# A Mamba mixer and a quantised FFN on one core: the step order of four engines written anew

**Profiler page.** How to read it: one execution, slowest core, us unless ns; L and a number is a source line. 1 busy time by engine, 2 the same in 40 slices (tenths; PEclk the granted TensorE clock), 3 DMA queues, 4 the chain that set the end, 5 groups by cost and what they waited for, 6 DMA issues and landing times.

```text
span 229.6 us, 2849 instructions
## 1 busy us (share of the span) xinstructions
PE 193.3 (84%) x886; PEld 146.0 (64%) x886; DVE 189.1 (82%) x266; ACT 175.3 (76%) x269; POOL 144.9 (63%) x142
## 2 busy tenths in 40 slices
PE   3298989989999999999999999939999965892472
PEld 2076668768777898786867877828865753341351
DVE  0985897989999999986999979799999658746861
ACT  2164969988970898897959989996988955779751
POOL 0040037834772976601969099999599998968871
PEclk9999999999999999999999999997999999599569
DMA  6639930004040005410000204300000000100011
GB/s 186 227 85 383 421 144 6 0 0 166 26 178 0 0 0 174 139 58 0 3 0 3 93 6 150 121 0 0 0 0 0 3 0 0 47 23 1 24 46 49
DMA packets 7135, 15.85 MB, mean 69 GB/s; under 512 B 904, under 2 KB 4432, under 8 KB 6992
## 3 DMA queue, kind: packets, MB, share of 16 engines
q1 hardware_dynamic: 6528, 14.90, 18.4%
q10 hardware_dynamic: 592, 0.77, 1.2%
HBM read 14.56 MB, written 1.11 MB: 68 GB/s over the span
## 4 chain that ended last, share of the span: by engine, by line
PE 27%; DVE 21%; POOL 19%; ACT 19%; issue 10%; DMA 1%; POOLq 0%; DVEq 0%; ACTq 0%
POOL st L753 9%; DVE st L909 8%; PE ps L490 6%; ACT dA L613 6%; PE ps L474 6%; PE ps L405 4%; ACT L707 3%; PE ps L527 2%; POOL sm L780 2%; POOL w_raw L789 2%; ACT L689 2%; ACT siluz L689 2%; DVE diagB L894 2%; PE ps L424 1%; DVE sp_mask L856 1%
## 5 line engine op out<-in xcount | busy, mean ns | idle before, releaser
L753 POOL TENSOR_TENSOR st<-st,bc 128x1024 f32<-128x1024 f32 x32 | 75.7, 2374 | 42.7 <-DVE st L909 42.4
L909 DVE TENSOR_TENSOR_SCAN st<-dA,ps 128x1024 f32<-128x1024 f32 x32 | 72.4, 2275 | 3.0 <-PE ps L474 1.6
L474 PE MATMUL ps<-diagB,dtuT 128*128 128x256 f32 x256 | 62.5, 390 | 1.5 <-DVE dtuT L902 0.6
L490 PE MATMUL ps<-st,id_f 128*128 128x256 f32 x256 | 59.7, 381 | 2.3 <-POOL st L753 2.3
L474 PEld LDWEIGHTS ps<-diagB,dtuT 128*128 128x128 f32 x256 | 48.0, 194 | 11.7 <-issue 3.3
L490 PEld LDWEIGHTS ps<-st,id_f 128*128 128x128 f32 x256 | 48.0, 190 | 10.1 <-POOL st L753 3.9
L613 ACT ACTIVATE dA<-dt,negA 128x255 f32<-128x255 f32 x128 | 53.0, 495 | 0.1
L894 DVE TENSOR_TENSOR diagB<-id_f,ps 128x1024 f32<-128x1024 f32 x16 | 18.8, 1202 | 1.5 <-PE ps L424 1.5
L789 POOL TENSOR_TENSOR w_raw<-w_raw,rows_sb 128x1024 f32<-128x1024 f32 x6 | 14.1, 2354 | 7.2 <-DVE w_raw L1002 7.2
L527 PE MATMUL ps<-rows_sb,diag 128*128 128x512 f32 x32 | 17.2, 662 | 0.4 <-ACT w_raw L646 0.4
L984 DVE BATCH_NORM_STATS2 stats<-w_raw 128x6 f32<-128x512 f32 x16 | 10.3, 683 | 6.0 <-ACT w_raw L650 6.0
(11 more groups left out here) (120 smaller groups left out, 295.2 us busy)
## 6 DMA issues: line engine op xcount, KB each, us to landing
bc<-spread SPq DMA_DIRECT2D x16, 512.0 KB, 3.6
rows_sb<-rows SPq DMA_DIRECT2D x1, 1664.0 KB, 14.3
x_nat<-x SPq DMA_DIRECT2D x2, 512.0 KB, 7.3
w_raw<-w1T SPq DMA_DIRECT2D x1, 1024.0 KB, 9.0
w_raw<-w2T SPq DMA_DIRECT2D x1, 1024.0 KB, 11.0
out<-res SPq DMA_DIRECT2D x8, 128.0 KB, 1.7
taps_sb<-taps ACTq DMA_DIRECT2D x1, 512.0 KB, 4.9
ctx_sb<-ctxT SPq DMA_DIRECT2D x1, 384.0 KB, 5.5
```

The lines of the kernel that those rows point to most:

```text
L474: mm = nc.tensor.matmul(o[:, i:i + 2, t, :], dtuT[:, b % 2, h, t, :], diagB[:, b % 2, t, n:n + 2, :], start=True, stop=True)
L490: mm = nc.tensor.matmul(yacc, id_f[:, :], st[:, k % ST_RING, i * L:(i + 1) * L], start=False, stop=ng == GROUPS - 1 and i == SG - 1)
L753: tt(s, s, bc[:, ng].rearrange("p s l -> p (s l)"), ALU.mult).then_inc(prod_done, 1)
L909: nc.vector.tensor_tensor_scan(st[:, k % ST_RING, :], dA[:, k % DA_RING, :], slot(k), 0.0, ALU.mult, ALU.add).then_inc(scanned, 1)
```

**Old kernel.**

| quantity | value |
|---|---|
| median of 3 runs (lowest to highest) | 230.39 us (228.88 to 230.66) |
| profiled execution: its own time / span in the profile | 231.39 us / 229.6 us |
| mean granted TensorE clock | 0.955 |
| busy TensorE / VectorE / ScalarE / GpSimd | 193.3 / 189.1 / 175.3 / 144.9 us |
| scans on VectorE (L909) | 32 x 2275 ns |
| C products on GpSimd (L753) | 32 x 2374 ns |
| decays on ScalarE (L613) | 128 x 495 ns |
| table loads at L707 / L646 / L650 | 10 / 8 / 8, 1283 ns each |
| first scan starts / last scan starts | 26.1 / 179.9 us |

**Computes.**

```python
u  = silu(conv1d(in_proj @ ctx) + conv_b)
dt_low, Bm, Cm = split(x_proj @ u)
dt = softplus(dt_proj @ dt_low + dt_proj_b)
for t in range(256):                      # selective scan
    state = state * exp(dt[t] * A) + (dt[t] * u[t]) * Bm[t]
    y[t]  = (state * Cm[t]).sum(over the 16 states)
x = x + swap((y + D * u) * silu(layernorm(x)))
h = silu(bitlinear158(layernorm(x), w1, b1))     # RMS norm, int8-like rounding, ternary weights
h = layer_norm(gelu(h)) * ln_g + ln_b
x = x + bitlinear158(h, w2, b2)
```

**Patch.** Only the four tables are written anew. Each `work` step keeps its instructions and waits; each engine runs the same steps in another order. Slots are counted from 0 in each table. The exponential's table load is written where a step needs it, so the number of loads on ScalarE follows from the order. The whole ScalarE table, and the beginnings and ends of the others:

```diff
 VECTOR_AT = (
-    "spread_b:1 spread_b:2",
-    "spread_b:3 dt_half:1",
+    "spread_b:1 spread_b:2 spread_b:3 dt_half:1",
+    "",
     "dt_neg:1",
     "",
     "dt_mask:1 dt_sum:1",
-    "gate:0",
-    "dt_neg:2 x1:0",
-    "spread_b:4 spread_b:5",
-    "spread_b:6",
-    "spread_b:7 gate:1 dt_mask:2 dt_sum:2",
...
+    "",
+    "gate:0 x1:0",
+    "",
+    "spread_b:4 dt_neg:2 spread_b:5 spread_b:6",
+    "spread_b:7 gate:1 dt_mask:2",
+    "x1:1",
+    "dt_sum:2 wmean:0 ln1:0",
...
-    "bn2:4 scales2:2 amax2:3 gate:6",
-    "scales2:3",
-    "bn2:5 gain:4 x1:6 gate:7 x1:7 ln1:3 res:0 quant1:3 res:1 amax2:4 scales2:4 gain:5 amax2:5 res:2 "
-    "bn2:6 scales2:5 gain:6 res:3 amax2:6 bn2:7 scales2:6 gain:7 quant2:6 res:4 amax2:7 scales2:7 res:5 "
-    "quant2:7 res:6 res:7",
+    "amax2:2",
+    "gate:6 scales2:2",
+    "amax2:3 bn2:4 x1:6 bn2:5 scales2:3 gate:7 x1:7 ln1:3 res:0 quant1:3 res:1 gain:4 amax2:4 gain:5 "
+    "res:2 bn2:6 amax2:5 res:3 scales2:4 gain:6 scales2:5 amax2:6 bn2:7 gain:7 scales2:6 amax2:7 "
+    "scales2:7 quant2:6 res:4 quant2:7 res:5 res:6 res:7",
 )
 SCALAR_AT = (
-    "silu_u:1",
-    "",
-    "copy_xd:1 sum_weights:0",
+    "silu_u:1 silu_z:0",
+    "copy_xd:1",
     "dt_bias:1",
-    "copy_half:1",
-    "dt_exp:1 silu_u:2",
-    "silu_z:0 copy_xd:2 silu_z:1",
-    "copy_du:1 dt_bias:2 silu_z:2 dt_exp:2",
-    "",
-    "",
-    "",
-    "",
-    "",
-    "copy_du:2 sum_weights:1",
-    "",
-    "",
-    "",
-    "scale_weights:0",
+    "",
+    "silu_u:2 dt_exp:1",
+    "copy_half:1 sum_weights:0",
+    "copy_xd:2 copy_du:1",
+    "",
+    "",
+    "",
+    "dt_bias:2 dt_exp:2",
+    "",
+    "",
+    "sum_weights:1",
+    "",
+    "",
+    "silu_z:1 copy_du:2 scale_weights:0 silu_z:2 silu_z:3",
     "",
     "silu_u:3",
-    "scale_weights:1 copy_xd:3 silu_z:3",
-    "dt_bias:3 copy_q1:0 dt_exp:3",
-    "silu:0 gelu:0",
-    "norm:0 silu:1 gelu:1 copy_du:3",
-    "copy_q1:1",
-    "",
-    "silu:2 square:0 norm:1 gelu:2 silu:3",
-    "",
-    "scale2:0 square:1 gelu:3",
-    "scale2:1 copy_q2:0 norm:2",
-    "norm:3 copy_q2:1",
-    "copy_q1:2 square:2 silu:4 gelu:4 square:3 scale2:2",
-    "silu:5 scale2:3 gelu:5 norm:4 square:4 copy_q2:2 norm:5 copy_q2:3 copy_q1:3 scale2:4 silu:6 gelu:6 "
-    "square:5 silu:7 scale2:5 gelu:7 square:6 copy_q2:4 scale2:6 copy_q2:5 square:7 copy_q2:6 scale2:7 "
-    "copy_q2:7",
+    "",
+    "",
+    "scale_weights:1 copy_xd:3",
+    "dt_bias:3 dt_exp:3",
+    "copy_q1:0 silu:0 gelu:0 silu:1 norm:0 gelu:1 copy_du:3",
+    "norm:1 copy_q1:1 square:0",
+    "silu:2",
+    "",
+    "",
+    "gelu:2 square:1 scale2:0 silu:3 gelu:3 scale2:1",
+    "norm:2",
+    "copy_q2:0 copy_q2:1 copy_q1:2 square:2 norm:3",
+    "",
+    "silu:4 gelu:4 square:3 silu:5 scale2:2 gelu:5 scale2:3 norm:4 copy_q2:2 copy_q2:3 norm:5 copy_q1:3 "
+    "silu:6 gelu:6 square:4 silu:7 square:5 scale2:4 gelu:7 scale2:5 square:6 copy_q2:4 square:7 "
+    "scale2:6 copy_q2:5 scale2:7 copy_q2:6 copy_q2:7",
 )
 POOL_AT = (
...
     "root2b:2 shift:3",
-    "root2b:3 quant2:2",
-    "",
-    "root2a:4",
-    "root2a:5 shift:4 quant2:3 root1:3 out_scale:2 root2b:4 add_b2:1 out_scale:3 shift:5 quant2:4 "
-    "add_b2:2 root2b:5 root2a:6 out_scale:4 quant2:5 root2b:6 root2a:7 out_scale:5 root2b:7 out_scale:6 "
-    "out_scale:7 add_b2:3",
+    "",
+    "",
+    "",
+    "root2b:3 add_b2:2 quant2:2 root2a:4 quant2:3 root1:3 out_scale:2 root2a:5 out_scale:3 shift:4 "
+    "shift:5 root2b:4 root2a:6 out_scale:4 root2b:5 out_scale:5 quant2:4 root2a:7 root2b:6 quant2:5 "
+    "root2b:7 out_scale:6 add_b2:3 out_scale:7",
 )
 PE_AT = (
-    "xdbl:1 scale_b:1 dtraw:1 scale_b:2",
-    "turn_half:1 convolve:2 scale_b:3 scale_b:4 xdbl:2 scale_b:5",
-    "",
+    "xdbl:1 scale_b:1 dtraw:1 convolve:2 scale_b:2 scale_b:3 turn_half:1",
+    "",
+    "scale_b:4 xdbl:2 scale_b:5",
     "turn_du:1",
...
-    "turn_q2:2 turn_y:7 mm2:0 turn_q2:3 mm2:1 turn_q1:3 mm1:6 mm2:2 mm1:7 mm2:3 turn_q2:4 turn_q2:5 "
-    "mm2:4 turn_q2:6 mm2:5 mm2:6 turn_q2:7 mm2:7",
+    "turn_q2:2 turn_y:7 mm2:0 turn_q2:3 mm2:1 turn_q1:3 mm1:6 mm2:2 mm1:7 mm2:3 turn_q2:4 mm2:4 "
+    "turn_q2:5 turn_q2:6 mm2:5 turn_q2:7 mm2:6 mm2:7",
 )
```

More of the change, by code:

```diff
@@ L56 @@
     "dt_mask:1 dt_sum:1",
-    "gate:0",
-    "dt_neg:2 x1:0",
-    "spread_b:4 spread_b:5",
-    "spread_b:6",
-    "spread_b:7 gate:1 dt_mask:2 dt_sum:2",
+    "",
[6 more added lines that the diff above has]
+    "",
+    "spread_b:8 spread_b:9 spread_b:10 clip_weights:0 gate:2",
+    "spread_b:11",
+    "",
+    "",
+    "quant1:0 clip_weights:1 dt_neg:3 x1:2",
+    "dt_mask:3 gate:3",
+    "",
+    "x1:3 ln1:1 bn2:0",
+    "dt_sum:3 quant1:1 bn2:1 gain:0",
+    "gate:4",
+    "x1:4 gain:1 amax2:0 spread_b:12",
+    "",
+    "spread_b:13 amax2:1 scales2:0 bn2:2 spread_b:14",
+    "spread_b:15 scales2:1 gate:5",
+    "x1:5 bn2:3 ln1:2 gain:2 quant1:2",
+    "",
+    "gain:3",
+    "amax2:2",
[3 more added lines that the diff above has]
+    "scales2:7 quant2:6 res:4 quant2:7 res:5 res:6 res:7",
+)
+SCALAR_AT = (
+    "silu_u:1 silu_z:0",
+    "copy_xd:1",
+    "dt_bias:1",
+    "",
+    "silu_u:2 dt_exp:1",
+    "copy_half:1 sum_weights:0",
+    "copy_xd:2 copy_du:1",
     "",
@@ L82 @@
-    "bn2:4 scales2:2 amax2:3 gate:6",
-    "scales2:3",
-    "bn2:5 gain:4 x1:6 gate:7 x1:7 ln1:3 res:0 quant1:3 res:1 amax2:4 scales2:4 gain:5 amax2:5 res:2 "
-    "bn2:6 scales2:5 gain:6 res:3 amax2:6 bn2:7 scales2:6 gain:7 quant2:6 res:4 amax2:7 scales2:7 res:5 "
-    "quant2:7 res:6 res:7",
-)
-SCALAR_AT = (
-    "silu_u:1",
-    "",
-    "copy_xd:1 sum_weights:0",
-    "dt_bias:1",
-    "copy_half:1",
-    "dt_exp:1 silu_u:2",
-    "silu_z:0 copy_xd:2 silu_z:1",
-    "copy_du:1 dt_bias:2 silu_z:2 dt_exp:2",
-    "",
-    "",
-    "",
-    "",
-    "",
-    "copy_du:2 sum_weights:1",
-    "",
-    "",
-    "",
-    "scale_weights:0",
-    "",
-    "silu_u:3",
-    "scale_weights:1 copy_xd:3 silu_z:3",
-    "dt_bias:3 copy_q1:0 dt_exp:3",
-    "silu:0 gelu:0",
-    "norm:0 silu:1 gelu:1 copy_du:3",
-    "copy_q1:1",
-    "",
-    "silu:2 square:0 norm:1 gelu:2 silu:3",
-    "",
-    "scale2:0 square:1 gelu:3",
-    "scale2:1 copy_q2:0 norm:2",
-    "norm:3 copy_q2:1",
-    "copy_q1:2 square:2 silu:4 gelu:4 square:3 scale2:2",
-    "silu:5 scale2:3 gelu:5 norm:4 square:4 copy_q2:2 norm:5 copy_q2:3 copy_q1:3 scale2:4 silu:6 gelu:6 "
-    "square:5 silu:7 scale2:5 gelu:7 square:6 copy_q2:4 scale2:6 copy_q2:5 square:7 copy_q2:6 scale2:7 "
-    "copy_q2:7",
@@ new lines @@
+    "dt_bias:2 dt_exp:2",
+    "",
+    "",
+    "sum_weights:1",
+    "",
+    "",
+    "silu_z:1 copy_du:2 scale_weights:0 silu_z:2 silu_z:3",
+    "",
+    "silu_u:3",
+    "",
+    "",
+    "scale_weights:1 copy_xd:3",
[3 more added lines that the diff above has]
+    "silu:2",
+    "",
+    "",
+    "gelu:2 square:1 scale2:0 silu:3 gelu:3 scale2:1",
+    "norm:2",
+    "copy_q2:0 copy_q2:1 copy_q1:2 square:2 norm:3",
@@ L131 @@
     "",
+    "",
     "dt_series:2",
+    "",
+    "root1:0",
     "",
@@ L135 @@
     "",
-    "",
-    "",
-    "add_b2:0 root1:0",
+    "add_b2:0",
+    "",
+    "dt_series:3",
+    "",
+    "",
+    "root1:1",
+    "root2a:0 root2a:1 shift:0",
+    "root2b:0",
+    "",
+    "add_b2:1 shift:1",
+    "",
+    "quant2:0 root2b:1 root2a:2",
+    "quant2:1",
+    "root1:2 root2a:3 out_scale:0 out_scale:1 shift:2",
+    "root2b:2 shift:3",
     "",
@@ L141 @@
     "",
-    "",
-    "dt_series:3",
-    "root1:1 root2a:0",
-    "",
-    "",
-    "shift:0",
-    "root2a:1 root2b:0",
-    "",
[L150 to L154, removed]
-    "root2b:3 quant2:2",
-    "",
-    "root2a:4",
-    "root2a:5 shift:4 quant2:3 root1:3 out_scale:2 root2b:4 add_b2:1 out_scale:3 shift:5 quant2:4 "
-    "add_b2:2 root2b:5 root2a:6 out_scale:4 quant2:5 root2b:6 root2a:7 out_scale:5 root2b:7 out_scale:6 "
@@ L160 @@
-    "out_scale:7 add_b2:3",
-)
-PE_AT = (
-    "xdbl:1 scale_b:1 dtraw:1 scale_b:2",
-    "turn_half:1 convolve:2 scale_b:3 scale_b:4 xdbl:2 scale_b:5",
-    "",
-    "turn_du:1",
-    "dtraw:2 scale_b:6 turn_y:0",
-    "b_cols:1 scale_b:7 scale_b:8",
-    "",
-    "",
[L171 to L175, removed]
-    "",
-    "xdbl:3 scale_b:16",
-    "",
-    "dtraw:3 scale_b:17 turn_q1:0 mm1:0 turn_y:2 scale_b:18 turn_y:3 scale_b:19",
-    "scale_b:20 mm1:1 turn_du:3",
-    "scale_b:21 scale_b:22",
-    "",
[L183 to L191, removed]
+    "root2b:3 add_b2:2 quant2:2 root2a:4 quant2:3 root1:3 out_scale:2 root2a:5 out_scale:3 shift:4 "
@@ new lines @@
+    "shift:5 root2b:4 root2a:6 out_scale:4 root2b:5 out_scale:5 quant2:4 root2a:7 root2b:6 quant2:5 "
+    "root2b:7 out_scale:6 add_b2:3 out_scale:7",
+)
+PE_AT = (
+    "xdbl:1 scale_b:1 dtraw:1 convolve:2 scale_b:2 scale_b:3 turn_half:1",
+    "",
+    "scale_b:4 xdbl:2 scale_b:5",
+    "turn_du:1",
+    "scale_b:6 turn_y:0 scale_b:7 dtraw:2",
+    "b_cols:1",
+    "scale_b:8",
+    "",
```

(21 more changed lines are left out.)

**After the run.** The kernel now needs 2.9% less time.

| | before | after |
|---|---|---|
| median (lowest to highest) | 230.15 us (228.88 to 230.66) | 223.19 us (223.06 to 223.36) |
| ratio, 95% interval | | 0.9706 (0.9665 to 0.9747) |
| profiled execution: time / span | 231.39 / 229.6 us | 223.3 / 221.5 us |
| mean granted clock | 0.955 | 0.952 |
| busy TensorE / VectorE / ScalarE / GpSimd | 193.3 / 189.1 / 175.3 / 144.9 us | 188.1 / 182.1 / 167.6 / 144.6 us |

The new order is 7.0 us faster. The profiled execution of the kernel before took 1.2 us more than its median, so what the traces show stage by stage adds up to the 8.1 us between the two spans. ScalarE has six table loads fewer. But no operation was changed, and VectorE, which loads no tables, is busy 7.0 us less as well.

What follows compares the result with a forecast made beforehand. The prediction took no single engine to bound the scan phase, with GpSimd's last products holding its end. It summed 230.4 - 1.5 (early) - 3.0 (late) = 225.9 us, between 221.5 and 231.0.

Steps and rivals of the forecast that it cites:

- ScalarE's relief: Scan phase, 22 to 62 us: fewer table loads and later silu_z take 7.3 us off ScalarE; 1.5 us reach the end.
- From 62 to 150 us nothing: Middle of the scan phase: no gain, because TensorE and VectorE stay full and their work is the same.
- The late order takes 3.0 us off the last gate: End of scan phase: root2b:3, quant2:2, root2a:4 behind GpSimd's last product bring last gate 3.0 us forward; later work fits.
- The way to the other side: Last two tiles: work carried into slot 32 lengthens their chain; without early gain 233 us; slower by over 1% 0.16.

**Why the prediction was right on the whole, and where its steps were wrong.**

The prediction was 225.9 us, between 221.5 and 231.0, faster; measured were 223.19 us against 230.15, a gain of 7.0 us instead of 4.5. Direction and range held. That the number came this close is in part luck. Its three terms were 1.5 us up to 62 us, nothing from there to 150 us, and 3.0 us at the end. In the traces the lead of the new order was 3.4 us at unit 8 of 32 (at 60 to 64 us), grew by 4.4 us to gate 5 and by 3.1 us to the last gate, and 2.9 us were lost behind it: the first two terms were too small and the last, net, too large.

The main cause of the gain lies in the scan phase, up to about slot 28, in VectorE's timeline: VectorE was held less behind GpSimd and was idle less. By gate 5, the sixth of eight, VectorE had done the same 125.4 us of own work in both kernels and was 7.9 us ahead: 5.3 us because operations whose inputs all lie in SBUF stood less behind a running GpSimd product (8.7 us before, 3.4 after), and 2.6 us of idle time less. Two things are measured. What such a hold costs: three operations of 128x2 added to the new order, placed inside products, took 5.57 us with two SBUF inputs and 0.44 us with one, and the kernels took 229.0 and 224.3 us. And that the gain needs ScalarE's relief with it: with four of its early loads and two silu_z put back into the new order VectorE was held as little as before that edit, but idle 7.7 us more up to gate 5, and the kernel took 229.95 us. That fewer holds by themselves make the old order faster is not shown: with GpSimd's first eight products cut into pieces VectorE was held 3.2 us less up to gate 5, 2.0 us came back as idle time, and the kernel took 229.8 us, within the interval of no gain. The Trainium skill's rule (SBUF — State Buffer, "Who interferes with whom"), that the later of the two engines is blocked for the whole instruction of the other, would have each operation with two inputs take what is left of the product, and the trace agrees: the first began 0.09 us after a product of 2.36 us and took 2.29 us.

- **"ScalarE's relief frees 7.3 us, VectorE has only 4.6 us of idle time, 1.5 us of it come to the end" (first part).** The relief was real and the term was mis-sized. ScalarE ran six loads fewer in all, as counted, and was busy 31.8 us of the 40 us from 22 to 62 us instead of 36.4. At the start of unit 8 the lead was 3.4 us, not 1.5, and was made of something else: 5.1 us less of held time, less 1.6 us of more idle time. ScalarE's relief alone, in the old order, gave nothing (231.2 us, ratio 1.0022 with 0.9980 to 1.0064): VectorE was still held 7.4 us up to gate 5 and was idle 2.4 us more. But in the new order it is needed: with the loads put back the kernel took 6.8 us more, as idle time of VectorE. Bounding the gain by VectorE's idle time overlooked that its busy time could shrink.
- **"From 62 to 150 us nothing: TensorE and VectorE stay full and their work is the same."** This is the step that failed. The lead grew from 3.4 us at unit 8 to 7.9 us at gate 5. Own work was the same, as the prediction had it, but VectorE was not full. Of the 4.4 us only 0.2 are held time (3.1 us before and 2.9 after in this part) and 4.1 are idle time: in the old order VectorE waited 0.55 us ahead of 98.62 us for weights that ScalarE scaled, 2.12 us ahead of 105.06 us for ScalarE's dt_bias:3, which stood behind two table loads for silu_z:3, and 1.59 us ahead of 148.95 us for GpSimd's shift. That these three waits are what the new order took away is read from the traces and was not tried alone. That idle time could be read in the list of waits before; the prediction left it out.
- **"The late order takes 3.0 us off the last gate, and what is carried behind it finds spare time."** The size of the first half was right: the last gate gained 3.1 us from gate 5 on, and with the late slots put back it came 2.8 us later. That the size came out was luck. The prediction added 1.04 us for quant2:2 and 1.95 us in which GpSimd was said to stand still; but in these 1.95 us GpSimd was running a product (two of them fill 179.06 to 183.73 us). What left GpSimd's line between its last four products was root2b:3 with quant2:2 (2.1 us, 176.95 to 179.09 us) and root2a:4 (1.2 us, 183.82 to 185.06 us), 3.3 us together. The second half failed: the kernel with the late slots put back took 223.20 us against 223.19, so the whole of it was given back. Behind the gate the new order takes 43.1 us against 38.2: quant2:4 stands on GpSimd behind thirteen small operations, TensorE stands still 8.33 us for it, the mean granted clock falls from 1.00 to 0.60 (0.5 is 1.2 GHz, 1.0 is 2.4 GHz), and three of the last four products by w2 (L545) take 1.9 us instead of 1.04, against one of them with the late slots put back. That the wait for quant2:4 is what costs, among all that was moved there, is read from the trace and was not tried alone.
- **The way to the other side** (work carried into the last slot lands on the chain of the last tiles) did happen: the stretch behind the last gate took 2.9 us more than before and 4.9 us more than with the late slots put back. It was outweighed.

What stays open: why the new order meets fewer products is a matter of where each step happens to fall, and no single edit gave it. VectorE's dt_half:1 put ahead of the first scan, on top of ScalarE's relief, took away 1.35 us of hold and 2.0 us of idle time and still gained nothing (231.3 us); by the trace VectorE then waited 5.25 us for the inputs of unit 3, ahead of which TensorE ran convolve:2 (3.60 us). The split between held and idle time is from one execution of each kernel.

On the table loads the Trainium skill (ScalarE: Activation LUTs, "What ACT_TABLE_LOAD costs") gives 1283 ns a load, and this trace has 1283 ns. The Trainium skill adds about 1380 ns of drain to every switch. The measurement decides: in the kernel before, a load began at 38.75 us, 0.02 us after the activation ahead of it had ended, and the next activation began at 40.05 us, so that switch cost 1.3 us.

**What to carry to other kernels.**

Busy time is not work: compare each operation's length with the shortest of its form, and where a VectorE operation of SBUF inputs runs long, look for a GpSimd instruction that spans it, since no list of waits showed this here. Put such operations where GpSimd is idle, and those that read PSUM, scans or maxima inside its long instructions. When an order is changed on several engines, one engine's part alone may show nothing, as two did here, so test a part by taking it out of the new order as well as by putting it into the old; and look behind the last gate before counting a gain in front of it, for here a stand of TensorE of 8.33 us went with a granted clock of 0.60 instead of 1.00.

**What the runs showed of the hardware that was not expected.**

- An operation of 128x2 elements on VectorE took 2.29, 1.78 and 1.50 us when it began inside a GpSimd tensor_tensor of 2.36 us, and 0.14 us in a form with one input at the same places. A predicated copy was held too (2.79 us instead of 0.73), which by its operands (an integer mask and an f32 tensor) was not plain. A scan with one input in SBUF and one in PSUM never was.
- VectorE can come in between two GpSimd instructions: in the new order sp_e began at 31.86 us inside the first of two back-to-back products (29.91 to 35.03 us) and ended at 32.82 us, 0.55 us after the end of the first; the second product took 2.80 us instead of 2.36. With pieces of 726 ns operations were held 0.2 to 0.55 us each, several in a row, and pieces beside them took up to 1.2 us.
- GpSimd pays about 0.18 us per instruction, an estimate: four pieces of 256 columns took 2.90 us and one of 1024 took 2.37 ((4 x 0.726 - 2.37) / 3).
